# ScalarE's silu of v moved ahead of the level-3 eviction and the logarithm in a delta-rule attention kernel

## The diff under test

In ScalarE's list, silu of v of pair `m` stands behind the square of the output (`o_square`) and ahead of `x_out(m, 3)` and `decay_ln(b)`. Before, it stood behind both. Silu of k, the squares, the tanh and silu of v are then in one stretch that the kernel before runs with a single table load in front of silu of k; silu of v had its own. The first steps are reordered in the same way. In the last iteration `b` is absent, and `m` is pair 7.

```diff
@@ first_steps (ScalarE)
                 gate(0)
+                silu("v", v_s, 0)
+                x_out(0, 3)
                 decay_ln(1)
-                x_out(0, 3)
-                silu("v", v_s, 0)
                 decay_out(1)
@@ body (ScalarE)
                     o_out(s)
                     o_square(s)
                 if m is not None:
+                    silu("v", v_s, m)
                     x_out(m, 3)
                 if b is not None:
                     decay_ln(b)
-                if m is not None:
-                    silu("v", v_s, m)
-                if b is not None:
                     decay_out(b)
```

## The program it belongs to

```python
def step(S, inp):                       # per token, head; S is 128 x 128
    q_t, k_t, v_t, g_t, b_t = inp
    S = S * jnp.exp(g_t)[..., None]
    err = v_t - jnp.einsum('bhk,bhkv->bhv', k_t, S)
    S = S + b_t[..., None, None] * (k_t[..., None] * err[..., None, :])
    o_t = jnp.einsum('bhk,bhkv->bhv', q_t, S)
    return (S, o_t)
...
q, k, v = (silu(short_conv4(h @ w)) for w in (q_w, k_w, v_w))   # condensed
gk = -jnp.exp(A_log)[:, None] * jax.nn.softplus(g + dt_bias.reshape(H, Dk))
q = _l2norm(q) * Dk ** (-0.5); k = _l2norm(k)
o = _kda_scan(q, k, v, gk, beta)
o = o * jax.lax.rsqrt(jnp.mean(o * o, axis=-1, keepdims=True) + EPS_NORM) * o_norm_w
o = o * jax.nn.sigmoid(gate)
return o.reshape(B, T, H * Dv) @ o_w
...
x = x + attn(layernorm(x)) + hadamard_ffn(layernorm(x))         # condensed
```

## Baseline

| | |
|---|---|
| median of 3 runs | 552.85 us (551.71 to 557.71) |
| profiled execution | 553.71 us, span of its slowest core (core 1) 551.9 us |
| spans of the 8 cores | 541.9 to 551.9 us |
| busy, share of the span | TensorE 78%, VectorE 58%, GpSimd 51%, ScalarE 39% |
| mean granted clock of TensorE, core 1 | 0.765 |
| ScalarE table loads at L956 (silu) | 16 in all, 1283 ns each |
| silu of v at L956 | 8 in all, 1056 ns each |
| waits for silu of v | TensorE L660, 2.3 us in 3 times |
| idle before the exponential L1008, until VectorE L1415 | 7.3 us in 6 times |
| waits of TensorE L559 | weight loads 20.1 us, matmuls 16.2 us, for the eviction L1050 |

### Its profile

One profiled execution on the slowest core, in us unless ns is written; L12 is line 12 of the kernel. 1 busy time (PEld: TensorE's weight loads), 2 busy tenths in 40 slices (PEclk: granted clock), 3 DMA queues, 4 the chain that ended last, 5 costly groups with the idle time before them and its releaser, 6 DMA issues.

```text
span 551.9 us, 22630 instructions; the slowest of 8 cores (541.9 to 551.9 us)
## 1 busy us (share of the span) xinstructions
PE 432.2 (78%) x10136; PEld 339.7 (62%) x10136; DVE 318.0 (58%) x662; ACT 217.0 (39%) x387; POOL 282.9 (51%) x241
## 2 busy tenths in 40 slices
PE   0757848789879977888788977987788878986786
PEld 0325437556765676656656776567666667765675
DVE  4153657347653777358734875366845885349453
ACT  1353353332554355324634245325642373032221
POOL 2004646546566465556574656646664766667000
PEclk9865875688658885699559965888588875696799
DMA  8002010000020003000200002000100014000200
GB/s 224 3 0 79 3 51 4 1 4 3 4 99 2 3 4 100 1 2 4 99 2 2 4 23 80 1 2 6 50 2 2 4 50 155 21 5 4 77 1 10
DMA packets 5424, 16.51 MB, mean 30 GB/s; under 512 B 848, under 2 KB 1744, under 8 KB 4944
## 3 DMA queue, kind: packets, MB, share of 16 engines
q1 hardware_dynamic: 4464, 14.47, 8.1%
q10 hardware_dynamic: 864, 0.60, 0.4%
HBM read 14.94 MB, written 0.13 MB: 27 GB/s over the span
## 4 chain that ended last, share of the span: by engine, by line
PE 54%; ACT 15%; issue 14%; DVE 14%; DMA 1%; POOL 1%; DVEq 0%; ACTq 0%; POOLq 0%
PE ps L480 18%; PE ps L652 6%; PE ps L559 4%; PE ps L544 4%; PE ps L621 3%; PE ps L511 3%; PE ps L635 2%; PE ps L522 2%; DVE d L1415 2%; ACT L956 2%; DVE q L1238 2%; ACT k L928 2%; ACT level_matrices L930 2%; PE ps L588 2%; PE ps L605 2%
## 5 line engine op out<-in xcount | busy, mean ns | idle before, releaser
L366 POOL TENSOR_TENSOR kq<-kq,level_matrices 128x640 f32<-128x640 f32 x48 | 70.1, 1461 | 122.8 <-PE ps L511 100.2
L370 POOL TENSOR_TENSOR k<-k,level_matrices 128x512 f32<-128x512 f32 x48 | 70.7, 1474 | 0.0
L1238 DVE SCALAR_TENSOR_TENSOR k<-level_matrices,wa,k 128x511 f32<-128x511 f32 (+2 forms) x48 | 49.7, 1080 | 11.0 <-ACT level_matrices L930 11.0
L1238 DVE SCALAR_TENSOR_TENSOR v<-level_matrices,wb,v 128x511 f32<-128x511 f32 (+2 forms) x48 | 52.4, 1145 | 0.0
L559 PE MATMUL ps<-r_q,level_matrices 32*32 32x16 f32 x2560 | 36.9, 195 | 19.9 <-ACT level_matrices L1050 16.2
L544 PE MATMUL ps<-t_q,level_matrices 32*32 32x16 f32 x2048 | 30.6, 197 | 25.8 <-DVE t_q L1319 20.0
L559 PEld LDWEIGHTS ps<-r_q,level_matrices 32*32 32x32 f32 x2560 | 32.1, 127 | 27.6 <-ACT level_matrices L1050 20.1
L480 PE MATMUL ps<-xnT,wa 128*128 128x131 f32 (+1 forms) x128 | 41.1, 468 | 8.9 <-DVEq L1400 5.0
L544 PEld LDWEIGHTS ps<-t_q,level_matrices 32*32 32x32 f32 x2048 | 26.8, 129 | 30.3 <-DVE r_q L1325 15.7
L652 PE MATMUL ps<-ones,squares 128*128 128x64 f32 x160 | 31.4, 381 | 14.6 <-ACTq L982 9.1
L1325 DVE TENSOR_TENSOR r_q<-r_q,ps 128x128 f32<-128x128 f32 x40 | 11.4, 286 | 49.4 <-PE ps L559 48.0
(11 more groups left out here) (167 smaller groups left out, 958.1 us busy)
## 6 DMA issues: line engine op xcount, KB each, us to landing
wa<-in_rows_a SPq DMA_DIRECT2D x8, 652.0 KB, 5.9
wb<-in_rows_b SPq DMA_DIRECT2D x8, 392.0 KB, 4.0
wc<-in_o_w SPq DMA_DIRECT2D x8, 256.0 KB, 4.2
d<-in_w_gate SPq DMA_DIRECT2D x1, 1024.0 KB, 4.7
d<-in_w_up SPq DMA_DIRECT2D x1, 1024.0 KB, 6.8
level_matrices<-in_w_down SPq DMA_DIRECT2D x1, 1024.0 KB, 4.8
small<-in_small_w SPq DMA_DIRECT2D x1, 272.0 KB, 6.0
k_hat<-in_x SPq DMA_DIRECT2D x2, 128.0 KB, 3.3
```

Source lines behind the costliest of these rows:

```text
L366: pool.tensor_tensor(second, second, before[:, :, 0].unsqueeze(2).broadcast_to([P, n, run]), ALU.mult)\
L370: pool.tensor_tensor(first, first, keys_before.unsqueeze(3).broadcast_to([P, PAIR, SEQ >> l, run]), ALU.mult).then_inc(sem["scaled"], 1)
L1238: dve.scalar_tensor_tensor(y, x, taps[:, at:at + 1], y, ALU.mult, ALU.add)\
```

## Measured

New time over old: 1.0061, so slower.

| | before | after |
|---|---|---|
| median of 16 runs each | 552.88 us | 556.46 us |
| ratio | | 1.0061, 95% interval 1.0037 to 1.0086 |
| profiled execution, span of the slowest core | 551.9 us | 557.5 us |
| ScalarE table loads at L956 (silu), 8 pairs | 16 | 9 |
| ScalarE idle before the decay's exponential L1008, core 1 | 7.3 us in 6 times | 22.4 us in 7 times |

The account below looks back on a forecast made before the run. The prediction took the serial chain of levels as the bound, its level-3 eviction now behind silu and v's last tap: 0.8 + 0.7 + 2.0 = 3.5 us, less about half a microsecond, gives 555.8 us, range 552.3 to 559.5.

Parts of the forecast that it names:

- The saved load buys nothing.: Steady pairs, ScalarE before the decay's exponential: without one load and silu there, ScalarE only waits 2.34 us longer for VectorE's subtraction.
- Steady pairs lose nothing, pairs 1 and 6 lose 0.8 and 0.7 us.: Level-3 eviction behind silu of v: no loss in the steady pair, 0.8 us late in pair 1, 0.7 us in pair 6.
- The last pair loses 2.0 us, less half a microsecond for stalls.: Pair 7: silu ends at 502.64, VectorE's update comes 2.0 us late; issue stalls may swallow about half a microsecond of the sum.
- The transposes of v may give time back.: Way to no slowdown: TensorE's transposes, which waited 2.3 us for silu in three pairs, return what stalls leave, ending at 552.0 us.
- The sum.: Delays of pairs 1, 6 and 7: 0.8 + 0.7 + 2.0 = 3.5 us, less about half a microsecond for stalls.

## Looking back

### Why the total came out near the forecast, and two of its terms did not

The main cause of the 3.4 us (552.88 to 556.46 us, ratio 1.0061) is that ScalarE's level-3 eviction, a link of the serial chain of levels, now waits for silu of v, and silu for the last tap on VectorE; the table load that the move saves lay in idle time. With that wait made 2.0 us longer, by two copies of v between silu and the eviction in all pairs but the last, the kernel took 567.23 us (10.8 more than the changed one), and with the same copies placed behind the logarithm 555.63 us. With silu put behind the eviction, but still ahead of the logarithm, the span averaged over the eight cores of its executions was 545.9 us, against 548.4 after the change and 544.8 before.

- **"The saved load buys nothing."** Right. With silu of v replaced by a copy in its old place, which drops the load and moves nothing, the kernel took 552.33 us, ratio 1.0007 (0.9960 to 1.0053), and the idle time before the exponential of pair 3 on core 1 rose from 0.83 to 2.25 us: VectorE's subtraction ends last there. After the change it is 3.19 us. Timeline of the kernel before, the same pair, ahead of the exponential:

```profile
272.13 1.06 ACT L1000 ACTIVATE d<-d 128x1024 f32<-128x1024 f32 x1
273.21 1.28 ACT L956 ACT_TABLE_LOAD   x1
274.50 1.06 ACT L956 ACTIVATE v<-v 128x1024 f32<-128x1024 f32 x1
275.58 1.28 ACT L1008 ACT_TABLE_LOAD   x1
```

  In this case's traces a load takes 1283 ns and the next activation starts 0.01 us behind it (273.21 + 1.28 = 274.49, silu at 274.50). The Trainium skill, "ScalarE: Activation LUTs", section "What ACT_TABLE_LOAD costs", has the same 1283 ns, and adds about 1380 ns of drain for every switch of set; the traces differ there, with 0.02 us between the end of the logarithm (273.19) and the load (273.21), and the measurement decides. By that drain a load would be worth about twice as much, an estimate from that page, but still in idle time.
- **"Steady pairs lose nothing, pairs 1 and 6 lose 0.8 and 0.7 us."** The mechanism is right, the size too small, since it was read from one core. Where TensorE runs at the lower clock, silu ends before the product that the eviction waits for: 0 lost. Where it runs fast, the eviction had come as early as 4.74 us after the update of level 2 and now can't come before 6.23. Over pairs 0 to 6 the eviction of before lay 1.3 to 4.0 us in sum too early for that on each of the eight cores, 2.1 on average, against 1.5 forecast; pair 1 on average takes 7.57 us from update 2 to 3 in place of 6.89. Putting the eviction back ahead of silu (and the logarithm behind it) brought pair 1 to 6.90 again, and the kernel to 553.91 us, ratio 1.0029 (0.9988 to 1.0070).
- **"The last pair loses 2.0 us, less half a microsecond for stalls."** The step that missed most. Locally it is exact: update 2 to update 3 takes 7.35 us in place of 5.36 on every core. But the next stretch is 1.3 us shorter (3.80 in place of 5.09 on average; 4.9 to 5.5 on the single cores before, 3.6 to 4.5 after), with TensorE's issue stalls in it shorter or gone. The timelines of core 0, product of level 4, before:

```profile
496.01 0.87 PE L559 MATMUL ps<-r_q,level_matrices 32*32 32x16 f32 x49 [0.39 <-ACT level_matrices L1050]
497.98 0.41 PE L559 MATMUL ps<-r_q,level_matrices 32*32 32x16 f32 x15 [1.09 <-issue]
```

  and after, where the 64 products run through:

```profile
501.42 1.17 PE L559 MATMUL ps<-r_q,level_matrices 32*32 32x16 f32 x64 [0.40 <-ACT level_matrices L1050]
```

  From update 2 to the end of the core 0.6 us are left (53.7 against 53.1, means of eight cores; 53.8 to 54.2 on seven of them against 53.1 to 53.4 on seven). With the new order in the last pair alone the kernel took 552.50 us, ratio 0.9966 (0.9924 to 1.0008); with the new order in all pairs but the last, 554.51 us, ratio 1.0028. These two medians point opposite ways (nothing and 2.0 us for the last pair); the spans averaged over the eight cores, 545.1 us against 544.8 before, and 548.1 against 548.4 after the change, give it about 0.3 us both times, together within 1.0, which excludes the 1.5 us that the forecast left it. The half microsecond that the forecast gave to such stalls was about a third of what they took.
- **The sum.** By the traces, 2.1 (pairs 0 to 6) + 0.6 (last pair) = 2.7 us, and pair 1's stretch from update 3 to 4 is 0.5 us longer (8.38 against 7.91), 3.2 us in all, against 3.4 measured by the ratio and 3.6 by the mean span. The forecast, 1.5 + 2.0 - 0.5 = 3.0 us, came near by luck, because two errors cancelled: the last pair was taken 0.9 us too dear (2.0 less the 0.5 allowed for stalls, against 0.6), the other pairs 1.1 us too cheap (1.5 against 2.1 + 0.5).
- **"The transposes of v may give time back."** They gave none that shows: TensorE waited 1.6 to 4.8 us a core for silu of v in front of them before, and nothing after, and the kernel is slower all the same. They stand in front of a product that waits for the eviction behind the exponential.

What stays open: by the slowest core's time the differences between the partial orders (0.3% each) are smaller than their intervals; the mean spans give pairs 0 to 6 about 3.3 us (548.1 against 544.8, within 1.4), and how that splits into the late eviction and the longer stretch behind it rests on the traces. TensorE's mean granted clock was 0.773 before, 0.770 after and 0.756 with the wait made longer; whether the waits lower it, and what part of the time that is, no run separates. Why the issue stalls is not shown by any row.

### What to carry to other kernels

Before moving work in front of an instruction that feeds another engine's chain, compare when the moved work's own operand is ready with when the chain's operand is, for every iteration and on several cores: here the slack that was there at a granted clock of 0.50 was gone at 0.81. A saved table load is worth what the wait behind it leaves: here the next step on ScalarE waited for VectorE, and 1.28 us less work a pair were as much more idle time. The last iteration of a pipeline, with parts absent, needs its own sum, and a delay there can fall into stalls that were being paid anyway, as 1.3 of 2.0 us did here.

### What was not expected of the hardware

A tiny VectorE multiply can take as long as GpSimd's whole pass. Core 1, behind pair 1's update of level 3: the coefficients (of the next pair), 128 x 8, took 0.17 us before, when GpSimd's pass (L366) came later, and 1.28 us after, started 0.02 us behind that pass. Timelines before (first two rows), and after:

```profile
153.06 0.17 DVE L1383 TENSOR_TENSOR coef<-tiny,beta 128x8 f32<-128x8 f32 x1
...
154.30 1.27 POOL L366 TENSOR_TENSOR kq<-kq,level_matrices 128x640 f32<-128x640 f32 x1 [2.93 <-PE ps L519]
```
```profile
151.29 1.27 POOL L366 TENSOR_TENSOR kq<-kq,level_matrices 128x640 f32<-128x640 f32 x1 [2.35 <-PE ps L519]
...
151.31 1.28 DVE L1381 TENSOR_TENSOR coef<-tiny,beta 128x8 f32<-128x8 f32 x1
```

With the eviction late, VectorE and the pass meet, and pair 1's stretch from update 3 to 4 is 8.38 us on average, 7.91 before; with two copies of v in front of the eviction it is 8.35. The small multiply is not always the one that pays: after the change it took 0.17 us on cores 4 and 6, and there the first subtraction behind it, started 0.2 to 0.3 us after the pass, took 2.09 and 2.15 us in place of 1.22. Either way the two subtractions end 5.6 to 5.7 us behind the update of level 3 on all eight cores, where before they ended at 4.8 to 4.9 on six and at 5.5 on two. That this is the whole of the 0.5 us was not tested by a run of its own: before, two cores with the early end (4.85 and 4.77) still took 8.03 and 8.57 us. The Trainium skill, "SBUF — State Buffer", section "SBUF: two separate sides", says that a VectorE instruction with two SBUF inputs and a GpSimd instruction exclude each other for a whole instruction; these rows agree.

The second is the size of what a stall gives back: 2.0 us of added delay in the last pair left 0.6 us at the end. TensorE stood still for some 4 us (4.06 on core 0) in front of the late eviction and ran its next products with shorter issue stalls; that the one brings the other is likely, but no run isolates it.
